# Four expert groups' rows summed by token and added into DRAM, in a fused attention and mixture-of-experts kernel

### What does this kernel compute?

```python
E, K, H, I = (64, 6, 256, 176)      # experts, picks, features, hidden width
CAP = 32
...
slot = jnp.where(valid, pos, CAP)
buf = jnp.zeros((E, CAP + 1, H), x.dtype).at[flat_i, slot].set(x[token_ids])
g = jnp.einsum('ech,ehi->eci', buf, w_gate)
u = jnp.einsum('ech,ehi->eci', buf, w_up)
y = jnp.einsum('eci,eih->ech', jax.nn.silu(g) * u, w_down)
out_slots = y[flat_i, slot] * (flat_w * valid)[:, None]
return out_slots.reshape(T, K, H).sum(axis=1)
...
x = x + ga * _L0_attn_ref(h, ...)
h = _layernorm(x, axis=-1) * (1 + cb) + sb
x = x + gb * _L0_ffn_ref(h, ...)      # ffn = experts + shared expert
```

### What does the change do?

The rows of the first four groups (`SPREAD = 4`) no longer go through `place` and 16 matmuls. Two matmuls with a 128x128 0/1 matrix (`same_s`, 1 where two rows of the group belong to the same token) give every row the sum of all rows of its token; ScalarE copies the sum to SBUF, and GpSimd writes it to a DRAM array `rest_d` by an indirect DMA that adds. The first row of a token goes to the token's row, the others to rows behind the array's used part. `rest_d` (1280 rows of 1 KB) is filled with zeros early on. To build `same_s`, the token numbers are stored to DRAM and read back to all partitions (256 KB). At step 13 ScalarE's queue loads the 1024 rows back (1 MB); VectorE adds batches 1 and 3 into their PSUM banks at step 15, and GpSimd multiplies batches 0 and 2 by the gate and adds them to `x_s`. The rows of group g+1 are turned on TensorE within step g, behind the gate and up matmuls, where they were turned at the head of step g+1. The step loops are unrolled on all engines.

The diff, cut to its core:

```diff
--- before.py
+++ after.py
@@ -30,8 +30,10 @@
 RING = 6
 ROW_BUFS = 6
 ROW = D + EXPERTS
-PEELED = GROUPS % RING
-ROUNDS = GROUPS // RING
+
+SPREAD = 4
+REST_STEP = 13
+REST_ROWS = T + 2 * P
 BIG = 3.0e38
 
 
@@ -42,6 +44,7 @@
 CH_K, CH_V, CH_Q, CH_O = 0, 2, [1, 3, 4, 5], [6, 7, 8, 9]
 CHUNKS = 10
 POOL_OUT = [0, 2]
+REST_DVE = [1, 3]
 LOW_DVE = [1, 2, 3, 4, 5, 6, 7, 8, 9]
 
 
@@ -203,6 +206,7 @@
         tmp_s = tail_s[:, 6 * SEQ:8 * SEQ].rearrange("p (t d) -> p t d", t=BT)
 
         out_tmp = tail_s[:].rearrange("p (b t d) -> p b t d", b=BATCH, t=BT)
+        rest = slots[:, 4 * SLOT:4 * SLOT + TT * D].rearrange("p (t d) -> p t d", t=TT)
         gb_prev = sb("gb_prev", [P, D])
         cand = [sb(f"cand{i}", [EXPERTS, CAP + SEQ]) for i in range(2)]
         ct_s = sb("ct_s", [P, DC, BATCH])
@@ -233,10 +237,22 @@
         tok_i = sb("tok_i", [P, GROUPS], U32)
         w_slot = sb("w_slot", [P, 2])
         zero_s = sb("zero_s", [P, 512], BF16)
+        row_to = sb("row_to", [P, SPREAD], U32)
+        again = sb("again", [P, SPREAD])[:]
+        away = sb("away", [P, SPREAD])[:]
+        dump = sb("dump", [P, 1])[:]
+        tok_row = split_s[:, 0:SPREAD * P].bitcast(F32).rearrange("p (g n) -> p g n", g=SPREAD)
+        same_s = split_s[:, 12 * D:12 * D + SPREAD * P].rearrange("p (g n) -> p g n", g=SPREAD)
+        same_low = area[:, 5268:5268 + SPREAD * P].rearrange("p (g n) -> p g n", g=SPREAD)
+
+        summed = [*(swu_s[:].rearrange("p c n -> p (c n)")[:, i * D:(i + 1) * D] for i in range(2)),
+                  *(h_t[:, i] for i in range(2)), *(area[:, 5268 + i * D:5268 + (i + 1) * D] for i in range(3))]
 
 
         mod_d = nc.dram_tensor("mod_d", (BATCH, 4 * D), F32, kind="Internal").ap()
         rows_d = nc.dram_tensor("rows_d", (T, ROW), F32, kind="Internal").ap()
+        rest_d = nc.dram_tensor("rest_d", (REST_ROWS, D), F32, kind="Internal").ap()
+        tok_d = nc.dram_tensor("tok_d", (EXPERTS, CAP), F32, kind="Internal").ap()
 
 
         h0_ready, h0_hi = sem("h0_ready"), sem("h0_hi")
...
@@ -394,6 +414,9 @@
             sp.wait_ge(mod_rows, 2)
             sp.dma_start(mod_d, modr_s).then_inc(mod_stored, 16)
             sp.wait_ge(mod_stored, 16)
+            sp.wait_ge(zero_ready, 1)
+            sp.dma_start(rest_d.rearrange("(t p) d -> p t d", p=P),
+                         zero_s[:].bitcast(F32).unsqueeze(1).to_broadcast([P, REST_ROWS // P, D])).then_inc(rest_zero, 16)
             sp.dma_start(mod_s[:], mod_d[0, :].partition_broadcast(P)).then_inc(in_modrow, 16)
 
             def row_step(b):
@@ -424,6 +447,12 @@
             load_slot(5, 5)
             for b in range(BATCH):
                 sp.dma_start(gb_all[:, b, :], mod_d[b, 3 * D:4 * D].partition_broadcast(P)).then_inc(in_gb, 16)
+            sp.wait_ge(tok_e_ready, 1)
+            sp.dma_start(tok_d, tok_e[:]).then_inc(tok_stored, 16)
+            sp.wait_ge(row_stored, 16 * (BATCH + 1))
+            sp.wait_ge(tok_stored, 16)
+            sp.dma_start(tok_row.rearrange("p g n -> p (g n)"),
+                         tok_d.rearrange("e s -> (e s)")[0:SPREAD * P].partition_broadcast(P)).then_inc(in_tok_row, 16)
             for g in range(RING, GROUPS + 1):
                 if g < GROUPS:
                     sp.wait_ge(gu_full, g - RING + 1)
...
@@ -570,7 +599,40 @@
                     rows_s[:, g % ROW_BUFS, :], None, rows_d, bass.IndirectOffsetOnAxis(tok_i[:, g:g + 1], axis=0),
                     bounds_check=T - 1, oob_is_err=False).then_inc(rows_in[g % ROW_BUFS], 16)
 
-
+            def scatter(g):
+
+                pool.wait_ge(sum_taken, g + 1)
+                need(pool, scattered, 16 * g)
+                if g == 0:
+                    pool.wait_ge(to_ready, 1)
+                    pool.wait_ge(rest_zero, 16)
+                nc.gpsimd.indirect_dma_start(
+                    rest_d, bass.IndirectOffsetOnAxis(row_to[:, g:g + 1], axis=0), summed[g], None,
+                    bounds_check=REST_ROWS - 1, oob_is_err=True, compute_op=ALU.add).then_inc(scattered, 16)
+
+            ahead = ROW_BUFS + 3
+            for g in range(ahead):
+                gather(g)
+            for s in range(SPREAD):
+                scatter(s)
+                for g in range(ahead, min(ahead + 2, GROUPS)):
+                    gather(g)
+                ahead = min(ahead + 2, GROUPS)
+            for g in range(ahead, GROUPS):
+                gather(g)
+
+            pool.wait_ge(rest_in, 16)
+            pool.wait_ge(in_gb, 16 * BATCH)
+            pool.wait_ge(post_done, BATCH - 1)
+            for i, b in enumerate(POOL_OUT):
+                part = rest[:, BT * b:BT * b + BT, :]
+                tiles = x_s[:, BT * b:BT * b + BT, :]
+                nc.gpsimd.tensor_tensor(part, part, gb_all[:, b, :].unsqueeze(1).to_broadcast([P, BT, D]), ALU.mult)\
+                  .then_inc(rest_step, 1)
+                pool.wait_ge(rest_step, 2 * i + 1)
+                nc.gpsimd.tensor_tensor(tiles, tiles, part, ALU.add).then_inc(rest_step, 1)
+
+            pool.wait_ge(rest_step, 2 * len(POOL_OUT))
             for b in POOL_OUT:
                 pool.wait_ge(out_scaled, b + 1)
                 tiles = x_s[:, BT * b:BT * b + BT, :]
@@ -792,12 +854,18 @@
             for n in range(3, 6):
                 end_tanh(n)
 
-            def group_step(g, u, rows=True, ends=True):
-                if rows:
-
-                    act.wait_ge(gt_full, g + 1)
-                    nc.scalar.activation(hb_t[:, u % 2], gt_bank[:, 0:DC * P].rearrange("p (c s) -> p c s", c=DC),
-                                         ACT.Copy).then_inc(hb_ready, 1)
+            def hidden_rows(g):
+                act.wait_ge(gt_full, g + 1)
+                nc.scalar.activation(hb_t[:, g % 2], gt_bank[:, 0:DC * P].rearrange("p (c s) -> p c s", c=DC),
+                                     ACT.Copy).then_inc(hb_ready, 1)
+
+            def group_step(g):
+                rows, ends = g < GROUPS, g > 0
+                if g == REST_STEP:
+                    act.wait_ge(scattered, 16 * SPREAD)
+                    nc.scalar.dma_start(rest, rest_d[0:T, :].rearrange("(t p) d -> p t d", p=P)).then_inc(rest_in, 16)
+                if g == 0:
+                    hidden_rows(0)
                 if ends:
 
                     act.wait_ge(ht_full, g)
@@ -809,21 +877,22 @@
                 if rows:
                     act.wait_ge(gu_full, g + 1)
                     nc.scalar.activation(eg_x, gu_bank[:, 0:INTER], ACT.Tanh, scale=0.5).then_inc(eg_x_ready, 1)
+                if g + 1 < GROUPS:
+                    hidden_rows(g + 1)
+                if 0 <= g - 2 < SPREAD:
+                    act.wait_ge(back_done, g - 1)
+                    nc.scalar.activation(summed[g - 2], ht_bank[:, 0:D], ACT.Copy).then_inc(sum_taken, 1)
                 if ends:
 
                     act.wait_ge(y_full, g)
                     act.wait_ge(w_ready, g)
-                    v = (u + 1) % 2
+                    v = (g + 1) % 2
                     need(act, back_done, g - 2)
                     nc.scalar.activation(y_hi[v][:], y_bank[:, 0:D], ACT.Copy, scale=w_slot[:, v:v + 1])\
                       .then_inc(hi_ready, 1)
 
-            for u in range(PEELED):
-                group_step(u, u, ends=u > 0)
-            with act.Fori(0, ROUNDS) as k:
-                for i in range(RING):
-                    group_step(RING * k + (PEELED + i), (PEELED + i) % RING)
-            group_step(GROUPS, GROUPS % RING, rows=False)
+            for g in range(GROUPS + 1):
+                group_step(g)
 
 
...
@@ -1258,42 +1327,79 @@
             tail.end_hidden(5)
             tail.shared_out_before()
             tail.end_start()
-            dve.wait_ge(in_iota, 16)
-
-            def group_step(g, u, rows=True, ends=True, count=None):
+
+            same = Steps(dve, same_step, 0)
+
+            def same_tokens():
+
+                dve.wait_ge(in_tok_row, 16)
+                V.tensor_tensor(same_s, tok_row, tok[:, 0:SPREAD].unsqueeze(2).to_broadcast([P, SPREAD, P]),
+                                ALU.is_equal).then_inc(same_ready, 1)
+
+            def first_rows_of_tokens():
+                dve.wait_ge(same_ready, 1)
+                same.done(V.scalar_tensor_tensor(same_low, mask_s[:, 0].unsqueeze(1).to_broadcast([P, SPREAD, P]), -1.0,
+                                                 same_s.bitcast(F32), ALU.is_lt, ALU.mult))
+                same.done(V.tensor_scalar(dump, rank[:, 0:1], -1.0, float(2 * T + 1), ALU.mult, ALU.add))
+
+            def rows_to():
+
+                same.wait()
+                same.done(V.tensor_reduce(again, same_low, AX_X, ALU.max))
+                same.done(V.tensor_scalar(away, tok[:, 0:SPREAD], -1.0, dump, ALU.mult, ALU.add))
+                same.wait()
+                same.done(V.tensor_tensor(away, away, again, ALU.mult))
+                same.wait()
+                V.tensor_tensor(row_to[:], tok[:, 0:SPREAD], away, ALU.add).then_inc(to_ready, 1)
+
```

(129 more changed lines are left out.)

### What does the profiler show before the change?

How to read it: one execution, slowest core, us unless ns; L and a number is a source line. 1 busy time by engine, 2 the same in 40 slices (tenths; PEclk the granted TensorE clock), 3 DMA queues, 4 the chain that set the end, 5 groups by cost and what they waited for, 6 DMA issues and landing times.

```text
span 390.5 us, 7681 instructions
## 1 busy us (share of the span) xinstructions
PE 356.9 (91%) x2620; PEld 288.7 (74%) x2620; DVE 262.0 (67%) x554; ACT 218.7 (56%) x609; POOL 174.0 (45%) x158
## 2 busy tenths in 40 slices
PE   8869899898899999889999988699999799999993
PEld 4755678797798899778889977588876366666663
DVE  4794688758786865878686599867588744444434
ACT  3769978645977634597763559767211333333320
POOL 2558799634865243486424348744001732210002
PEclk9998999999999999999999999999999999999997
DMA  7990000100001001000000100596596799999943
GB/s 265 386 345 5 2 0 3 55 2 0 3 1 35 0 3 54 0 0 0 34 0 0 55 1 0 176 362 234 205 350 238 247 367 361 340 352 341 354 131 107
DMA packets 21043, 52.84 MB, mean 135 GB/s; under 512 B 3124, under 2 KB 10004, under 8 KB 21016
## 3 DMA queue, kind: packets, MB, share of 16 engines
q1 hardware_dynamic: 19288, 49.22, 36.5%
q0 software_dynamic: 768, 2.62, 2.0%
q10 hardware_dynamic: 960, 0.66, 0.6%
HBM read 50.11 MB, written 2.38 MB: 134 GB/s over the span
## 4 chain that ended last, share of the span: by engine, by line
PE 37%; DVE 21%; ACT 12%; POOL 11%; issue 9%; DMA 5%; SPq 4%; DVEq 0%; POOLq 0%; ACTq 0%
PE bank L1473 9%; ACT area L631 6%; PE bank L1391 5%; DMA rotation<-in_w_down_b 5%; PE bank L1674 4%; DVE mixing L934 3%; PE bank L1716 3%; PE bank L1458 2%; POOL area L514 2%; PE bank L1484 2%; POOL area L507 2%; DVE nmax L912 2%; PE bank L1492 2%; DVE split_s L940 2%; DVE area L899 2%
## 5 line engine op out<-in xcount | busy, mean ns | idle before, releaser
L1391 PE MATMUL bank<-h_cur,weights 128*128 128x256 f32 x456 | 61.1, 287 | 7.5 <-ACT rotation L594 6.9
L1391 PEld LDWEIGHTS bank<-h_cur,weights 128*128 128x128 f32 x456 | 56.7, 191 | 13.8 <-ACT rotation L594 8.7
L631 ACT ACTIVATE area<-bank,nmax 128x128 f32<-128x128 f32 (+1 forms) x128 | 52.2, 421 | 20.1 <-DVE nmax L912 19.4
L499 POOL TENSOR_TENSOR rotation<-rotation 128x512 f32<-128x512 f32 x24 | 32.4, 1350 | 49.2 <-ACT rotation L594 48.9
L514 POOL TENSOR_TENSOR area<-area,rinv 128x512 f32<-128x512 f32 x32 | 36.6, 1164 | 34.8 <-DVE rinv L918 34.8
L1473 PE MATMUL bank<-weights,split_s 128*128 128x256 f32 x384 | 50.2, 286 | 2.1 <-DVE split_s L940 1.9
L1473 PEld LDWEIGHTS bank<-weights,split_s 128*128 128x128 f32 x384 | 47.2, 191 | 4.4 <-issue 3.8
L899 DVE TENSOR_TENSOR area<-bank,rotation 128x512 f32<-128x512 f32 x40 | 27.1, 686 | 17.9 <-PE bank L1391 17.5
L1458 PE MATMUL bank<-mixing 128*128 128x512 f32 x144 | 37.4, 404 | 0.0
L912 DVE TENSOR_REDUCE nmax<-bank 128x2 f32<-128x512 f32 (+1 forms) x48 | 32.1, 681 | 7.4 <-PE bank L1429 7.2
L569 POOL DMA_INDIRECT area<-rows_d,tok_i x16 | 16.4, 1026 | 43.4 <-DVE w_slot L1272 22.4
(11 more groups left out here) (167 smaller groups left out, 679.6 us busy)
## 6 DMA issues: line engine op xcount, KB each, us to landing
slots<-in_w_gate SPq DMA_DIRECT2D x11, 704.0 KB, 10.4
slots<-in_w_up SPq DMA_DIRECT2D x11, 704.0 KB, 13.4
slots<-in_w_down_a SPq DMA_DIRECT2D x11, 512.0 KB, 12.6
slots<-in_w_down_b SPq DMA_DIRECT2D x22, 96.0 KB, 14.1
rotation<-in_w_gate SPq DMA_DIRECT2D x3, 704.0 KB, 11.2
rotation<-in_w_up SPq DMA_DIRECT2D x3, 704.0 KB, 14.4
slots<-in_wq SPq DMA_DIRECT2D x4, 512.0 KB, 10.0
slots<-in_wo SPq DMA_DIRECT2D x4, 512.0 KB, 10.9
```

The source lines that it names most:

```text
L499: nc.gpsimd.tensor_tensor(swapped(r), swapped(r), sin.unsqueeze(1).to_broadcast([P, 2, SEQ]), ALU.mult).then_inc(sin_done, 1)
L631: last = nc.scalar.activation(dst[:, g % 2, h, :], scores[:, n * w:(n + 1) * w], ACT.Exp, bias=nmax[:, g % 2, col:col + 1], accum_out=psum ...
L1391: last = mm(dst[:, i * SEQ:(i + 1) * SEQ], by_feature(k)[:, u, c, h * HD:(h + 1) * HD], h_cur[:, v, c, :], start=(c == u == v == 0), stop= ...
```

### What were the times without the change?

| what | value |
|---|---|
| median of 3 executions | 393.19 us (392.55 to 393.21) |
| profiled execution, its own time | 392.35 us |
| its span on the core | 390.5 us |
| TensorE busy | 356.9 us, 91% |
| VectorE busy | 262.0 us, 67% |
| ScalarE busy | 218.7 us, 56% |
| GpSimd busy | 174.0 us, 45% |
| DMA packets | 52.84 MB, mean 135 GB/s |

### What was expected?

The prediction took the full DMA engines as the bound: 5 to 6 us more DMA, less 1.7 us from a shorter TensorE, so 3 to 4.5 us later. It gave 396.5 us, range 391.5 to 400.5.

### Faster or slower?

New time over old: 1.0204, so slower.

| | before | changed |
|---|---|---|
| median | 393.2 us (392.55 to 393.24, 4 runs) | 401.68 us (398.13 to 402.81, 4 runs) |
| ratio, 95% interval | | 1.0204 (1.0138 to 1.0271) |
| profiled execution, its span | 390.5 us | 399.2 us |
| matmul instructions on TensorE | 2620 | 2562 |
| DMA packets | 52.84 MB | 56.04 MB |

The changed kernel is 2.0% slower, 8.5 us between the medians and 8.7 us between the spans. Its executions differ among themselves by 4.7 us. Those of the kernel before differ by 0.7 us here, but by 3.9 us over the 13 executions beside the first four experiments.

What follows compares the result with a forecast made beforehand.

Steps and rivals of the forecast that it cites:

- The DMA engines and not TensorE set the end: Expert groups, 310 to 370 us: DMA share 1.02 to 1.03, so a shorter TensorE reaches the last groups early and waits.
- TensorE is relieved of 6.7 us: Expert groups: four times 16 matmuls removed, four times two added, at 0.12 us each, 6.7 us less on TensorE.
- 5 to 6 us more DMA, less 1.7 us that a shorter TensorE gives back, so 3 to 4.5 us later: Full DMA stretch of the groups: added transfers minus TensorE's possible gain, giving an end 3 to 4.5 us later.
- the 1.7 us back: End of the groups: most a shorter TensorE can bring, from last landing, about 376.4 us, to last down matmul, 378.13 us.
- The terms as listed: Added DMA: load of sums 3.0 us, adding writes 1.5 to 3.0 us, token numbers 0.7 us.
- The load is a matter of bandwidth only: Full DMA stretch: load of 1 MB of sums priced at 3.0 us, at about 350 GB/s.
- What TensorE's waiting does to its clock: Last groups: TensorE was expected to arrive early and wait there; no clock effect was given a size.
- The start of the groups: Before the groups: no own term; 256 KB of token numbers take 0.7 us, partly in the half-idle window before 310 us.
- What follows the last down matmuls stays: End of the kernel: what follows the last down matmul stays as it is, no change in time.

Runs made afterwards that it cites:

- the first four experiments: Four follow-ups to the changed kernel: zero matmuls in idle time, 400.23 us; no sums through DMA, 393.96; token read behind first gather, 400.07; rows turned ahead alone, 396.67.

### Why was the prediction right in its direction and wrong in its size?

The prediction gave 396.5 us, 3.3 us more than before the change. The kernel took 401.68 us, 8.5 us more.

The main cause of the slowdown is the DMA traffic of the sums: four writes that add 128 rows each into a DRAM array, and one load of its 1024 rows back, 1 MB. With the four adding writes and the load of 1 MB left out, and everything else of the change kept, the kernel took 393.96 us, where the whole change took 401.68 and the kernel before 392.8 beside it. With only the load left out it took 394.85 us. In the profiled executions this traffic is worth 6.1 of the 8.7 us between the spans. The load did the larger part of the harm, and in three ways: it delayed the last weights, VectorE waited for it in the path of the last group, and TensorE's clock fell in the idle time that came of this.

**The DMA engines and not TensorE set the end: right.** The prediction read this from a DMA share of 1.02 to 1.03 beside a TensorE that was busy too. TensorE did get ahead, by 5.3 us at group 7, and gave it all back in waits for weights. With the sums' traffic left out, the down matmuls of group 14 came 70.6 us after the first gate and up matmul, as before the change (70.7), and the kernel still gained nothing: ratio 1.0021 (0.9988 to 1.0054). The two limits lie close, though. In the profile of that run TensorE waited for weights for 0.39 us only, because a drop of the clock in the first groups had cost it 2.5 us and its longer steps most of the rest. With all rows added back on TensorE and only the new order kept, it never waited for weights, and the stretch took 74.5 us.

**TensorE is relieved of 6.7 us: too high.** The prediction took 56 matmuls fewer per four groups at 0.12 us. The four steps became 1.38 us shorter each, 5.5 us. Turning the rows a step ahead was given no term, yet it made each of the other steps 0.34 us longer (5.15 instead of 4.81; with the old order put back and all else kept, 4.81 again). Counted from the first start of one kind of matmul to the first start of the next, gate and up take 1.32 us where they took 1.21, and the two turning matmuls 0.37 instead of 0.19. Alone, turning ahead with unrolled loops cost 3.9 us (396.67 against 392.79). In the whole change TensorE waits for weights anyway: with the old order put back there the kernel took 399.65 us, which the intervals do not tell apart from 401.68, so how much of the cost is left is open. Why the new order costs 0.34 us is not settled.

**5 to 6 us more DMA, less 1.7 us that a shorter TensorE gives back, so 3 to 4.5 us later: right for the weights, by luck.** The down matmuls of group 14 came 3.14 us later, counted from the first gate and up matmul. But the load was worth 1.7 us of that stretch, where the sum had 3.0, the writes 1.5, and the 1.7 us back did not come: with the sums' traffic left out, that stretch was 0.1 us shorter than before the change, and from the down matmuls of group 14 to those of group 15 it took 2.45 us in both. Two terms that were too large cancel. The terms as listed also add up to 5.2 to 6.7 us and not 5 to 6.

**The load is a matter of bandwidth only: the step that failed.** The sum priced it as 1 MB at 350 GB/s, 3.0 us, with no wait for its landing. It took 20.0 us to land beside a full queue of weights; the zero fill of 1.25 MB, with no weights beside it, had landed in 5.7 us. And it had a reader: in step 15, the last that starts a group, VectorE waited 5.17 us for it before it could make the last hidden rows. Its late landing mattered as much as its bytes. The Trainium skill, page "DMA: Bandwidth & Descriptors", section "Queues, rings and completion order", says that each DMA engine takes turns between the queues that have work, a packet at a time. With that the trace agrees: from 370 to 375 us the queue of the weights moved 339 packets and that of the sums 337, but of 4.2 KB and 1.0 KB on average. So the load got a fifth of the bytes, and before that some 4 us went by from its issue to its first packet. No run here varied the size of the packets or the queue. Even with the clock held up by matmuls on zeros, the stretch from the down matmuls of group 14 to the last 40 adding matmuls took 4.50 us, and 3.59 without the load. So the wait for the sums cost about 0.9 us.

**What TensorE's waiting does to its clock: left out.** The sum let TensorE wait at no cost beyond the wait. After idle times of 1.06 and 1.77 us in the last step the granted clock was 0.50, 1.2 instead of 2.4 GHz, from 382 to 387 us, and the down matmuls took 1.08 us instead of 0.64. With matmuls on zeros in that idle time the profile shows a clock of 1.00 and 1.9 us less for the stretch (4.50 instead of 6.36). The Trainium skill, page "TensorE: Matmul & The Clock Gate", section "Part 1: The HAM clock gate", describes this as a gate with two states, 1.2 and 2.4 GHz, that goes by how busy the engine has been lately. With that the trace agrees: with the idle time filled the lower state did not come.

**The start of the groups, which had no term of its own: 2.75 us later in the profiled execution.** 1.35 us are the read of the 256 KB of token numbers, which ran beside the first gather; with the read issued behind it, the gather's rows were there 3.25 us after its issue instead of 4.61. The prediction had put this read in a half-idle window and priced it by the engines' share. But the first gather was the transfer that everything waited for. The other 1.4 us had been lost when that gather was issued. 0.2 of them were there at 250 us, and 1.2 came in attention, where the clock was at 0.50 from 252 to 254 us in this execution (window, length, busy us of PE, PEld, DVE, ACT and POOL, granted clock, DMA share, GB/s):

```profile
250.00:251.00 1.00, 0.34 (x4) 0.15 (x2) 0.38 (x2) 0.97 (x3) 0.64 (x1) 1.00 0.97 214
251.00:252.00 1.00, 0.22 (x1) 0.25 (x2) 1.00 (x2) 0.97 (x3) 0.92 (x2) 0.71 0.90 321
252.00:253.00 1.00, 1.00 (x3) 0.73 (x3) 1.00 (x3) 0.99 (x2) 1.00 (x2) 0.50 0.99 411
```

TensorE idles at this place in the kernel before as well, for the same 1.4 us twice, without a drop. Of the six profiled kernels with the zero fill of the DRAM array, four dropped here and two did not. One of the two still issued the gather 1.2 us late, as 1.1 us had been lost before 250 us. What of this the change brings about stays open. The zero fill itself cost nothing that shows: at 250 us the kernel with it was 0.2 us behind the kernel before, and so was the kernel without it.

**What follows the last down matmuls stays: right but for the clock.** From the last 40 adding matmuls to the end it took 11.2 us before and 11.3 after. From the last down matmuls it took 12.4 and 13.3 us: the down matmuls themselves still ran at the lower clock. These 0.9 us are part of the 1.9 below.

Together: 1.4 (lost before the first gather, 1.2 of it with the clock) + 1.35 (token numbers) + 3.1 (weights later) + 1.9 (clock at the end) + 0.9 (wait for the sums) is 8.7 us, the difference of the two spans. The prediction held only the third term; it had 0.7 us for the token numbers, but as bytes in that same term.

### What carries over to other kernels?

Where the DMA engines were full, taking work off a compute engine bought nothing, and bytes added there delayed the work that waits: 1.5 MB, 4.5 us at 350 GB/s, made the last weights 3.3 us later. Price a new transfer twice: by its bytes at the measured rate, and by its time to landing under that load against the moment at which its first reader needs it. And when a change makes TensorE wait where it was busy, look at the granted clock of the next microseconds: the work behind the wait may run at half speed.

### What did the runs show that was not expected?

- The lower clock came behind waits of 1.8 us or less, a few of them close together: 1.06 and 1.77 us in the changed kernel, 0.92 and 1.77 us in the run with rows turned at the head of the step. It did not come in the changed kernel behind 0.90 and 1.39 us one group earlier, and in attention it came behind the same 1.36 and 1.44 us in some profiled executions and not in others.
- A plain load of 1 MB took 20.0 us to land beside the weights, 20.1 to 20.6 us in the three other profiles where it ran in full. In each of the four, the queues of weights and sums moved the same number of packets from 370 to 375 us, to within 3.
- The same matmuls in another order made the step 0.34 us longer, with no wait shown in the profile.
- The four adding writes of 128 KB took 8.4 and 8.8 us each to land and cost 1.5 us of the weights' time together in the profiles, 0.9 us between the medians. The profile counts 0.5 MB written for them and nothing more read, and 0.5 MB is 1.5 us at 350 GB/s.
